# A two-layer transformer kernel: the row maxima of head group 0 moved out of a stretch of their own, half of them into the last batch of the first layer, half beside group 0's own exponentials

## The chip, the core and the metric

The kernel runs on one core of one Trainium2 chip. The metric is the device time of one execution in microseconds. Five engines work side by side and meet through semaphores: TensorE (PE: matmuls and transposes; PEld is its weight load), VectorE (DVE), ScalarE (ACT), GpSimd (POOL), and SyncE (SP), which here only issues DMA transfers.

## What is computed

`x` has 4 batches of 1024 tokens with 128 channels. Two layers follow one another.

```python
xn = _layernorm(x); x = x + _L0_attn_ref(xn, ...) + _L0_ffn_ref(xn, ...)   # linear attention, spiking FFN
xn = _layernorm(x); x = x + _L1_attn_ref(xn, ...) + _L1_ffn_ref(xn, ...)   # below
# _L1_attn_ref
x_norm = x * rsqrt(mean(x**2) + EPS) * norm_scale
q, k = apply_rope(x_norm @ Wq), apply_rope(x_norm @ Wk); v = x_norm @ Wv    # 16 heads of 8
scores  = q k^T / sqrt(8) + causal mask
weights = softmax(scores)                       # exact maximum of each row is taken off
out     = (weights v) @ Wo
# _L1_ffn_ref: x and the hidden layer are quantized to FP4 in blocks of 16 ahead of each product
```

## The kernel before

**Phase 1, the batches.** `batches` (L424) runs a software pipeline of five stages. In the stage `(a, b)` batch `a` goes through layer 0 and batch `b` through the end of its attention, its second normalization and the projections of layer 1. The last stage is `batch(None, 3, None)`: only batch 3 is left, so most engines have little to do. Its steps are: the numerators of the linear attention (L660), their division (L1530, L1531), the transposes (L561), `project` (L625), `add_attention` (L1517), `moments` (L1431 to L1440), two powers on POOL (L1227, L1232), the normalization to `xa` (L1574), its transposes (L561) and copies on ACT (L993), the products `qk1` (L633) and `v1` (L641), `rotate` (L1493, L1494 and, as the rotation's addition, L1498), and the split of q and k into three bf16 parts (`high_parts` on ACT, L1007 and L1008; `low_parts` on POOL, L1201, L1205, L1208). SP stores the parts in DRAM (`store_parts`) and loads them back as stacks of a head group (`load_stack`).

**Phase 2, the groups.** There are 16 groups of 4 heads of one batch. A group has 12 steps (`STEPS`): steps 0 to 3 are the first 512 rows, steps 4 to 11 the second. In a step PE makes pieces of scores (`score`, L755; 38 pieces in a group, 11 of them in steps 0 to 3), ACT takes their exponentials (L1137), POOL masks the diagonal ones (L1324), and PE multiplies them with v (`probs_v`, L780). The maxima must be there ahead of the scores, because the negated maximum is a row of the stacked operand: `score_max` (L744, PE) makes the scores of one head and 128 rows, `row_max` (L1612, DVE) reduces them. A group has 32 such units, numbered by block of rows `tb` and head; the width of a unit is 128 (`tb` + 1), so units 0 to 15 are 128 to 512 wide and 16 to 31 are 640 to 1024 wide. When 16 units are done, `split_m` (POOL, L1282 to L1286) splits the maxima in three bf16 parts, `turn_m` (PE, L764) turns them, `take_m` (ACT, L1060) copies them, and `load_m` (SP, L498) puts them into the stack; the first score of steps 0 and 4 waits for it (`m_in`).

While group n is at work, the maxima of group n + 1 are made beside it: `SHARE` says how much of their cost goes to each step (`units_of`). The input of the FP4 layer of the next group (`norm_x`, `fp4_x`, `end_x`, `turn_xq`, `take_xq`) is made there too, as are `gate_up` (L804), `fp4_h` and `down` (L823). For group 0 there is no group ahead. So all its 32 units, its FP4 input and the constants of `vg` stand between `phase1_over` and the first group, in the order written out by hand on each engine:

```python
for i in range(X_STEPS + 1): fp4_x(0, i)          # DVE, L1656 to L1659
for u in range(EARLY): row_max(0, u)
for u in range(EARLY):                            # PE, L849 to L854
    score_max(0, 0, u)
    if u == 19: turn_m(0, 0)
```

On POOL the `vg` memsets (L1249, L1253), `norm_x(0)` (L1272), `end_x(0)`, `norm_x(1)`, `split_m(0, 0)`, the zeros of the third stack (L1167, L1171, L1349) and `split_m(0, 1)` stand there.

## Time and profile before

| | |
|---|---|
| median of 3 runs (lowest, highest) | 947.85 us (946.84, 947.9) |
| the profiled execution | 949.35 us, its span 947.6 us |
| mean granted clock of TensorE | 0.941 |
| busy: PE, DVE, ACT, POOL | 767.7, 718.0, 494.2, 461.6 us |
| chain that ended last | PE 54%, DVE 18%, ACT 15%, issue 10%, POOL 3% |

The span runs from the first to the last instruction; the execution's own time is 1.75 us more. The granted clock is a share of full speed: 1.00 is 2.4 GHz, 0.50 is 1.2 GHz. "Issue" in the chain is time in which an engine waited for nothing that the profile shows.

### The profile page before, as it was taken

The page shows a single profiled execution, that of the slowest core. Times are in us where ns is not written, and L with a number is a line of the kernel's source. Part 1 is how long each engine was busy: PE and PEld are TensorE (multiplying, and loading weights), DVE is VectorE, ACT ScalarE, POOL GpSimd, SP SyncE. Part 2 cuts the span into 40 slices and gives each one's busy share as a digit, 9 for nine tenths or more (in the row PEclk, how much of TensorE's full clock was granted, in tenths as well). Part 3 has the DMA queues.
Part 4 walks back from the last instruction along what each step waited for, and adds up shares of the span by engine and source line. Part 5 has one row for each costly group of instructions (what it writes and reads, how often), then busy time and mean ns, then how long its engine had stood idle before and what let it go on. Part 6 is the DMA issues. An engine that isn't in the chain of part 4 may idle for free.

```text
span 947.6 us, 14530 instructions
## 1 busy us (share of the span) xinstructions
PE 767.7 (81%) x4843; PEld 390.7 (41%) x4843; DVE 718.0 (76%) x1748; ACT 494.2 (52%) x996; POOL 461.6 (49%) x677
## 2 busy tenths in 40 slices
PE   2649768777752799898898998888999989889887
PEld 1437546454541133343433433434344334343354
DVE  5795896969732988778788787787877877878733
ACT  0333324325201066666666766766666667666663
POOL 5422373453627445545455446455554564555422
PEclk9889979979967589999999999999999999999999
DMA  6100011020131222021020220220201202200002
GB/s 199 33 1 1 1 34 34 1 68 0 34 67 54 47 35 35 2 35 26 10 35 6 31 36 2 34 33 4 35 16 21 36 1 35 35 2 1 2 24 67
DMA packets 26905, 27.79 MB, mean 29 GB/s; under 512 B 3024, under 2 KB 20304, under 8 KB 26704
## 3 DMA queue, kind: packets, MB, share of 16 engines
q1 hardware_dynamic: 26832, 26.87, 14.1%
q8 instruction: 39, 0.64, 0.3%
q14 instruction: 34, 0.28, 0.1%
HBM read 18.08 MB, written 8.39 MB: 28 GB/s over the span
## 4 chain that ended last, share of the span: by engine, by line
PE 54%; DVE 18%; ACT 15%; issue 10%; POOL 3%; DVEq 0%; ACTq 0%; POOLq 0%
PE PC L780 14%; PE PB L755 11%; ACT area L1137 8%; PE PA L744 8%; PE PD L804 4%; PE PD L823 3%; PE PA L625 2%; PE PA L633 2%; ACT area L1087 2%; DVE area L1510 2%; DVE area L1478 2%; DVE PA L1612 2%; PE PA L587 1%; ACT area L1116 1%; PE PD L815 1%
## 5 line engine op out<-in xcount | busy, mean ns | idle before, releaser
L1612 DVE CUSTOM_DVE_ANT_0 PA<-PA,strip 128x896 f32<-128x896 f32 (+7 forms) x512 | 378.0, 782 | 65.7 <-PE PA L744 61.6
L1137 ACT ACTIVATE area<-PB 128x512 f32<-128x512 f32 (+1 forms) x512 | 284.8, 587 | 155.3 <-PE PB L755 154.9
L755 PE MATMUL PB<-area 99*128 99x512 bf16 (+3 forms) x768 | 216.6, 331 | 51.4 <-ACT area L1137 28.8
L744 PE MATMUL PA<-area 96*128 96x512 bf16 (+3 forms) x768 | 201.2, 338 | 30.7 <-DVE area L1612 28.3
L755 PEld LDWEIGHTS PB<-area 99*128 99x128 bf16 x768 | 66.4, 97 | 179.2 <-ACT area L1137 103.3
L1324 POOL TENSOR_SCALAR_AFFINE_SELECT area<-area 128x256 f32<-128x256 f32 x160 | 64.5, 407 | 130.8 <-ACT area L1137 129.5
L780 PE MATMUL PC<-area 128*32 128x512 f32 (+2 forms) x1152 | 126.2, 541 | 0.0
L744 PEld LDWEIGHTS PA<-area 96*128 96x128 bf16 x768 | 70.9, 99 | 100.6 <-DVE area L1612 60.4
L1324 POOL TENSOR_SCALAR_AFFINE_SELECT cossin<-cossin 128x512 f32<-128x512 f32 (+1 forms) x64 | 44.2, 691 | 121.1 <-ACT cossin L1137 121.1
L561 PE MATMUL PC<-ident,area 128*128 128x128 f32 x128 | 22.8, 307 | 68.0 <-DVE area L1510 37.6
L1612 DVE DVE_READ_ACCUMULATOR2_ANT area<- 128x1 f32 x512 | 73.0, 143 | 0.0
L1137 ACT ACTIVATE cossin<-PB 128x384 f32<-128x384 f32 (+1 forms) x96 | 50.2, 526 | 43.1 <-PE PB L755 42.5
L1186 POOL TENSOR_TENSOR area<-area 128x1024 f32<-128x1024 f32 x8 | 20.0, 2501 | 79.8 <-ACT area L983 79.8
L780 PEld LDWEIGHTS PC<-area 128*32 128x32 f32 x1152 | 27.7, 108 | 56.4 <-issue 40.6
L561 PEld LDWEIGHTS PC<-ident,area 128*128 128x128 f32 x128 | 16.0, 155 | 78.6 <-issue 58.4
L804 PE MATMUL PD<-w_gu,area 128*128 128x512 f32 (+3 forms) x128 | 48.4, 480 | 0.0
L633 PE MATMUL PA<-area,ws 128*128 128x512 f32 x64 | 40.4, 768 | 5.5 <-ACT area L993 5.5
L1665 DVE TENSOR_TENSOR x_all<-PD,x_all 128x256 f32<-128x256 f32 x16 | 6.8, 424 | 44.5 <-PE PD L823 44.5
L966 ACT ACTIVATE area<-PB 128x512 f32<-128x512 f32 x32 | 18.8, 588 | 40.8 <-PE PB L598 40.7
L1201 POOL TENSOR_TENSOR area<-area 128x512 bf16<-128x512 f32 x16 | 20.5, 1302 | 32.4 <-ACT area L1008 32.4
L607 PE MATMUL PB<-w_pf,area 128*128 128x128 f32 x256 | 30.2, 276 | 6.9 <-ACT area L968 6.9
L1374 DVE TENSOR_REDUCE area<-area 128x16 f32<-128x256 f32 (+2 forms) x33 | 22.1, 671 | 16.7 <-POOL area L1272 16.2
(154 smaller groups left out, 1298.9 us busy)
## 6 DMA issues: line engine op xcount, KB each, us to landing
qparts<-area SPq DMA_DIRECT2D x24, 128.0 KB, 2.4
kparts<-area SPq DMA_DIRECT2D x24, 128.0 KB, 2.4
area<-qparts SPq DMA_DIRECT2D x16, 192.0 KB
area<-kparts SPq DMA_DIRECT2D x16, 192.0 KB
x_all<-in SPq DMA_DIRECT2D x4, 512.0 KB, 4.1
area<-qparts SPq DMA_DIRECT2D x16, 128.0 KB
area<-kparts SPq DMA_DIRECT2D x16, 128.0 KB
out<-area SPq DMA_DIRECT2D x8, 256.0 KB, 2.3
```

The source lines that it names most:

```text
L561: last = tr(PC[:, i * P:(i + 1) * P], tile(i), ident[:, :])
L607: last = mm(PB[:, 0, i * P:(i + 1) * P], h0[:, f, i * P:(i + 1) * P], w_pf[:, f, :], start=(f == 0), stop=(f == FB - 1))
L633: last = mm(PA[:, 2 * (1 - z) + n, :], ws[:, 2 * z + n, :], xaT[:, c * W:(c + 1) * W], start=True, stop=True)
L744: last = mm(PA[:, max_bank(u) + s0 // 512, 0:sw], qst[par][0:KA, j, tb * P:(tb + 1) * P], kst[par][0:KA, j, s0:s0 + sw], start=True, stop= ...
L755: last = mm(PB[:, (BEFORE[k] + p) % 2, h * w:(h + 1) * w], kst[par][0:KM, HP[k] * p + h, s * P:(s + 1) * P], qst[par][0:KM, HP[k] * p + h, ...
L780: last = mm(PC[32 * j:32 * j + 32, off:W], vg[par][:, s, j, :], probs[k % SLOTS][:, j, off:W], start=(s == 0), stop=(k in (FIRST1 - 1, NS ...
L804: last = mm(PD[:, a0 - f0:a1 - f0], xqT[:, i * P:(i + 1) * P], w_gu[:, a0 - i * 2 * I1:a1 - i * 2 * I1], start=True, stop=True)
L823: last = mm(PD[:, i * P:(i + 1) * P], hT[:, i, m, :], w_d[:, m, :], start=(m == 0), stop=(m == IB - 1))
L1137: av(probs[k % SLOTS][:, hp * p:hp * (p + 1), off:W], PB[:, (BEFORE[k] + p) % 2, 0:hp * w].rearrange("p (h t) -> p h t", h=hp), ACT.Exp).t ...
L1324: nc.gpsimd.affine_select(out=pr, in_=pr, pattern=[[0, HG // nm], [1, P]], compare_op=ALU.is_ge, fill=0.0, base=0, channel_multiplier=-1). ...
L1374: return v.tensor_reduce(amax, src, AX_X, ALU.max, apply_absolute_value=True)
L1612: v.tensor_tensor_reduce(scores, scores, strip[:, T - w:T], 1.0, -3.4e38, ALU.add, ALU.max, mx[:, tb // CT, tb % CT, j:j + 1]).then_inc(ma ...
```

## The change

Of group 0's 32 units, 0 to 15 go into the last batch, together with `norm_x(0)`, the six steps of `fp4_x(0)`, `end_x(0)`, `split_m(0, 0)`, `turn_m(0, 0)`, `turn_xq(0)`, their copies and the constants of `vg`. There the units use the PSUM tiles PD and PB in turn (`max_rows`), two in flight instead of three or four. Units 16 to 31 go into steps 0 to 3 of group 0 (5, 5, 3, 3), followed by the first 8 units of group 1; the rest of group 1 is spread over steps 4 to 11 by `FSHARE`. `turn_m(0, 1)` comes after the last piece of step 3. The stacks of groups 0 and 1 are loaded right after batch 0's parts are stored. The low parts of the last half batch go into steps 0 to 2 of group 0 on POOL, and the zeros of the third stack are copied by three DMAs from the first.

```diff
+        OWN = CT * HG
+        LEAD = 8
+        own_of = [range(OWN + sum([5, 5, 3, 3][:k]), OWN + sum([5, 5, 3, 3][:k + 1])) for k in range(CT)]
+        FSHARE = [12, 4, 7, 4, 10, 11, 9, 6]
...
+        def units_in(n, k):
+            if n == NG - 1:
+                return []
+            if n > 0:
+                return [(n + 1, u) for u in units_of[k]]
+            own = [(0, u) for u in own_of[k]] if k < CT else []
+            return own + [(1, u) for u in (range(LEAD) if k == CT - 1 else first_of[k])]
+        def max_rows(n, u):
+            if n == 0 and u < OWN:
+                return PD[:, :] if u % 2 else PB[:, 0, :]
...
@@ SP
+            for b in range(B - 1):
+                store_parts(b)
+                if b == 0:
+                    sp.wait_ge(stacks_set, 2)
+                    sp.wait_ge(parts_out, 1 + 96 * NCH)
+                    load_stack(0, 0)
+                    sp.wait_ge(stage_in, 96)
+                    load_stack(1, 1)
-            load_stack(0, 0)
+            load_m(0, 0, 0)
             store_parts(B - 1)
-            load_m(0, 0, 0)
-            load_stack(1, 1)
             def sp_group(n, par, first, final):
                 if first:
-                    sp.wait_ge(stacks_set, 4)
+                    load_m(n, par, 1)
+                    sp.wait_ge(parts_out, 1 + 96 * NCH * B)
+                    for dst, src, row in ((qst[2], qst[0], 6 * D), (kst[2], kst[0], 6 * D), (kst[2], kst[0], KA)):
+                        end = KA if row < KA else P
+                        sp.dma_start(dst[row:end, :, :], src[row:end, :, :]).then_inc(third_set, 16)
+                    sp.wait_ge(third_set, 48)
@@ PE, last batch
+                if a is None:
+                    pe.wait_ge(stage_in, 96)
+                    pe.wait_ge(drive_ready, 1 + NCH * B)
+                    for u in range(8):
+                        score_max(0, 0, u)
...
                     turn_xa(b, 0)
+                    if a is None:
+                        for u in range(8, 10):
+                            score_max(0, 0, u)
...
                     qk1(b, 0, 0)
...
+                    if a is None:
+                        for u in range(10, 14):
+                            score_max(0, 0, u)
                     v1(b, 0)
                     qk1(b, 0, 1)
+                    if a is None:
+                        for u in range(14, OWN):
+                            score_max(0, 0, u)
...
                     qk1(b, 1, 0)
+                if a is None:
+                    turn_m(0, 0)
+                    turn_xq(0)
@@ PE, group
+                    if e == BEFORE[CT] - 1 and first:
+                        pe.wait_ge(gu_taken, 2)
+                        turn_m(0, 1)
@@ ACT, last batch
                     take_xa(b, 1)
+                    if a is None:
+                        act.wait_ge(xq_turned, 1)
+                        take_m(0, 0)
+                        take_xq(0)
                     high_parts(b, 0)
@@ ACT, group
-                    if p == 5:
+                    if p == (BEFORE[CT] - 1 if first else 5):
                         take_m(n, 1)
@@ POOL, last batch
+                if a is None:
+                    pool.wait_ge(num_ready, 1 + NCH * B)
+                    norm_x(0)
+                    fill_v(range(2))
+                    load_v(0, 0)
...
+                if a is None:
+                    end_x(0)
+                    split_m(0, 0)
+                    norm_x(1)
                 if b is not None:
                     low_parts(b, 0)
@@ POOL, group
+                    if first and k == 0:
+                        low_difference(B - 1, 1)
+                    if first and k == 1:
+                        low_sum(B - 1, 1)
+                    if first and k == 2:
+                        low_rest(B - 1, 1)
+                    if first and k == 3:
+                        split_m(0, 1)
+                        pool.wait_ge(parts_ready, 1 + 2 * NCH * B)
+                        fill_v((2,))
@@ DVE, last batch
                     moments(b, mean2[:, bass.ds(b * TT, TT)], var2, ve2, var2_ready)
+                if a is None:
+                    for u in range(4):
+                        fp4_x(0, u)
+                        row_max(0, u)
...
+                if a is None:
+                    for u in range(4, 8):
+                        if u <= X_STEPS:
+                            fp4_x(0, u)
+                        row_max(0, u)
...
-                if b is not None:
+                if a is None:
+                    for u in range(8, 14):
+                        row_max(0, u)
+                    rotate(b, 0, lambda: [row_max(0, u) for u in range(14, OWN)])
+                elif b is not None:
                     rotate(b, 0)
```

What moved on PE at the end of the last batch. L633 is `qk1`, L641 `v1`, L744 `score_max`, L755 `score`. Before, from the first transposes of `xa` to the first units:

```order
L561 MATMUL PC<-ident,area 128x128 x4
L633 MATMUL PA<-area,ws 128x512 x2
L641 MATMUL PB<-ws_v,area 128x128 x4
L633 MATMUL PA<-area,ws 128x512 x2
L561 MATMUL PC<-ident,area 128x128 x4
L633 MATMUL PA<-area,ws 128x512 x4
L641 MATMUL PB<-ws_v,area 128x128 x4
L744 MATMUL PA<-area 128x128 x4
```

The same stretch in the change, where L596 are the transposes, L668 `qk1`, L676 `v1`, L795 `score_max`, L815 `turn_m` and L846 `turn_xq`:

```order
L596 MATMUL PC<-ident,area 128x128 x4
L795 MATMUL PB<-area 128x384
L795 MATMUL PD<-area 128x384
L668 MATMUL PA<-area,ws 128x512 x2
L795 MATMUL PB<-area 128x384
L795 MATMUL PD<-area 128x384
L795 MATMUL PB<-area 128x512
L795 MATMUL PD<-area 128x512
L676 MATMUL PB<-ws_v,area 128x128 x4
L668 MATMUL PA<-area,ws 128x512 x2
L795 MATMUL PB<-area 128x512
L795 MATMUL PD<-area 128x512
```

Four units stand ahead of `v1(b, 0)` and of the second `qk1`, each behind a `row_max` of DVE, and two ahead of the next transposes.

On PE at the end of step 3 of group 0, the change has this (L806 is `score`, L831 `probs_v`); the first 512-wide L806 behind `turn_m` is the first score of step 4:

```order
L806 MATMUL PB<-area 128x128 x4
L795 MATMUL PA<-area 128x512 x6
L795 MATMUL PA<-area 128x128 x4
L795 MATMUL PA<-area 128x256 x4
L831 MATMUL PC<-area 32x512 x4
L831 MATMUL PC<-area 32x384 x4
L815 MATMUL PD<-identb,area 12x128 x4
L806 MATMUL PB<-area 128x512
```

Before, no transposes of maxima stand there:

```order
L755 MATMUL PB<-area 128x128 x4
L744 MATMUL PA<-area 128x512
L780 MATMUL PC<-area 32x512 x4
L780 MATMUL PC<-area 32x384 x4
L755 MATMUL PB<-area 128x512
```

The last three own units, eight units of group 1 and `turn_m` have come between the last score of the first half and the first of the second; the transposes stood five pieces earlier.

## Rows read from the trace of the kernel before

**Rows 1.** The chain of waits, us 250 to 345: start, us, what.

```profile
274.26 14.65 issue
...
306.95 1.59 POOL area L1272 x2
```

**Rows 2.** Instructions in order of time, last batch: start, us, engine, line, idle before.

```profile
270.30 1.65 POOL L1227 TENSOR_TENSOR rs<-area,half 128x8 f32<-128x8 f32 x1 [6.42 <-DVE area L1440]
...
277.47 3.78 PE L633 MATMUL PA<-area,ws 128*128 128x512 f32 x4 [0.69 <-ACT area L993]
...
281.36 0.69 DVE L1493 TENSOR_TENSOR area<-PA,cossin 128x512 f32<-128x512 f32 x1 [4.72 <-PE PA L633]
...
291.29 1.23 DVE L1498 TENSOR_TENSOR area<-area 128x1024 f32<-128x1024 f32 x1
```

**Rows 3.** The same view: the first wide unit, the first score of group 0, `gate_up`.

```profile
317.74 0.87 DVE L1612 CUSTOM_DVE_ANT_0 PA<-PA,strip 128x640 f32<-128x640 f32 x1
...
333.70 0.15 PEld L755 LDWEIGHTS PB<-area 99*128 99x128 bf16 x1
...
334.59 2.07 PE L804 MATMUL PD<-w_gu,area 128*128 128x512 f32 x2
```

**Rows 4.** Busy time by stretch; PEclk is the granted clock.

```profile
core 0: us, PE busy (x) PEld busy (x) DVE busy (x) ACT busy (x) POOL busy (x), PEclk, DMA share, GB/s
317.70:335.00 17.30, 14.84 (x40) 3.62 (x41) 16.68 (x35) 1.39 (x3) 7.56 (x10) 0.50 0.43 67
333.70:345.00 11.30, 11.06 (x60) 4.77 (x60) 9.34 (x39) 7.34 (x15) 4.16 (x12) 0.80 0.40 55
345.00:370.70 25.70, 22.51 (x152) 8.81 (x148) 21.51 (x44) 17.51 (x35) 15.85 (x23) 1.00 0.03 9
371.40:409.00 37.60, 33.89 (x237) 14.91 (x236) 30.70 (x83) 25.12 (x52) 19.90 (x34) 1.00 0.14 23
```

**Rows 5.** Groups by line and shape on VectorE, us 371.4 to 484.4: busy us, mean ns.

```profile
L1612 DVE CUSTOM_DVE_ANT_0 PA<-PA,strip 128x1024 f32<-128x1024 f32 x12 | 14.6, 1257 | 0.0
...
L1612 DVE CUSTOM_DVE_ANT_0 PA<-PA,strip 128x640 f32<-128x640 f32 x12 | 9.8, 858 | 0.4
...
L1612 DVE CUSTOM_DVE_ANT_0 PA<-PA,strip 128x256 f32<-128x256 f32 x12 | 4.8, 467 | 0.0
L1612 DVE CUSTOM_DVE_ANT_0 PA<-PA,strip 128x128 f32<-128x128 f32 x13 | 3.6, 314 | 2.6 <-PE PA L744 2.6
...
L1380 DVE SCALAR_TENSOR_TENSOR area<-area 128x256 f32<-128x256 f32 x3 | 1.3, 426 | 0.1
```

**Rows 6.** Instructions in order of time, TensorE alone, group 0, start of group 1.

```profile
343.33 1.71 PE L780 MATMUL PC<-area 128*32 128x512 f32 x16
344.98 0.39 PE L755 MATMUL PB<-area 99*128 99x512 bf16 x1
...
370.69 0.39 PE L755 MATMUL PB<-area 99*128 99x512 bf16 x1
```

**Rows 7.** Instructions in order of time: group 0's second-half maxima turned, copied, sent.

```profile
339.19 0.39 PE L764 MATMUL PD<-identb,area 128*12 128x128 bf16 x4
...
340.27 0.57 ACT L1060 ACTIVATE area<-PD 12x512 bf16<-12x512 bf16 x1
...
340.86 0.76 SPq L498 DMA_DIRECT2D area<-area  x1
```

**Rows 8.** DMA issues of the whole span: KB, us from issue to landing.

```profile
qparts<-area SPq DMA_DIRECT2D x24, 128.0 KB, 2.4
...
w_q<-in SPq DMA_DIRECT2D x1, 64.0 KB, 2.1
```

**Rows 9.** Instructions in order of time: additions on VectorE and GpSimd beside one another.

```profile
253.10 2.32 DVE L1498 TENSOR_TENSOR area<-area 128x1024 f32<-128x1024 f32 x1
...
291.31 3.33 POOL L1205 TENSOR_TENSOR area<-area 128x512 f32<-128x512 bf16 x2
...
299.52 2.27 POOL L1205 TENSOR_TENSOR area<-area 128x512 f32<-128x512 bf16 x2
```

More of the change, by code:

```diff
@@ L316, in build @@
         stage_in = sem("stage_in")
+        third_set = sem("third_set")
         vg_ready = sem("vg_ready")
@@ L516, in sp_group @@
                     load_stack(n + 2, (par + 2) % NST)
-                load_m(n, par, 1)
+                if not first:
+                    load_m(n, par, 1)
                 if not final:
@@ L866, in after @@
                         gate_up(n, 0)
-                    if e == 4:
+                    if e == 4 and not first:
                         pe.wait_ge(gu_taken, 3 * n + 1)
@@ L1485, in spikes, with rotate @@
                 dve.wait_ge(spikes_added, q + 1)
-            def rotate(b, c):
+            def rotate(b, c, between=None):
                 q = NCH * b + c
@@ L1495, in rotate @@
                                     ALU.mult).then_inc(rope_taken, 1)
+                    if z == 0 and between is not None:
+                        between()
                 dve.wait_ge(rope_taken, 1 + 2 * (q + 1))
```

138 lines of the change are left out of this document (64 added, 74 removed).

## The prediction

> **What bounds the kernel now.** I read the busy table first, then the time by stretch, then the chain of waits, then the timeline around the join of the two phases. A group in the middle is full: 37.6 us with PE busy 33.9 and DVE 30.7 [rows 4], and fifteen groups repeat that. Nothing in the change touches them. The join is different. The rotation's last addition ends at 291.29 + 1.23 = 292.5 [rows 2], and the first score of group 0 starts at 333.7 [rows 3]. For those 41.2 us the exponentials stand still. The chain there goes through POOL's parts, its memsets and `norm_x`, which ends at 308.5 [rows 1], then the six FP4 steps and the 32 units of `row_max` one after another. In the last batch, in contrast, DVE has holes: it waits 4.72 us for `qk1` [rows 2], and the chain has 14.65 us that it can't name [rows 1].
>
> **The change, part by part.** Times are on the scale of the trace before.
>
> *1. The stretch goes.* Minus 41.2 us. What stood in it must be paid in parts 2 to 4 or be hidden.
>
> *2. The last batch becomes longer.* After `moments` (270.2) DVE does four FP4 steps and four units of 128. The longest step takes 0.43 and a unit of 128 0.31 [rows 5]; starts lie about 0.08 closer than that, as the read of the accumulator runs beside the next. I count 1.4 for the four steps and 1.0 for the units: 2.4 to 2.5. POOL's power, for which DVE waits anyway, covers 1.7 (270.3 to 271.95 [rows 2]), so 0.8 shows. Behind it two steps and four units of 256 (0.39 each [rows 5]; with two in flight I add 0.3) take 2.4 against the 1.7 of a second such power: 0.7 more. `xa` is late by 1.5. Then PE has units 10 to 13 ahead of `v1` and of the second `qk1`. DVE can't do 10 to 13 while `qk1` runs (3.78 us at the half clock [rows 2]), since PE makes them behind it; four units of 384 and 512, 0.5 to 0.65 each between the rows for 256 and 640 [rows 5], are 2.3 us on PE's path. Units 14 and 15 between the halves of `rotate` add 1.3 to DVE, and `turn_m` waits for them and for POOL's split (five small operations, about 1.4) ahead of the last `qk1`. Followed along PE, ACT and DVE, `v1(b, 0)` starts near 284.7 where it was 281.0, the first addition ends near 292.2 (287.7), the last `qk1` at 294.1, the last addition at 296.9 instead of 292.5: **plus 4.4**. That holds with PE back at the full clock by 285, as it was before; at the half clock it is 6.5, and with less handshake 2.9.
>
> *3. Group 0's first half.* It took 345.0 - 333.7 = 11.3 us [rows 3, 6]. Now the score comes first and unit 16 behind it (0.9). Sixteen wide units took 17.1 us, 317.74 to 334.9 [rows 3], with PE at 0.50 and 14.84 of 17.30 us busy [rows 4]. Their bare time on DVE is less: from 0.86 to 1.26 us by width [rows 5], 1.06 in the mean, less 0.08, times sixteen: 15.6. To it come six FP4 steps of group 1 (0.43 for the longest [rows 5], 1.9 for all) and two `gate_up` that stand between units on PE: 2.07 us at the half clock [rows 3], half that at the full one, against one unit that DVE has in hand; 0.9 to 3.2 for both. So 18.4 at the full clock, and up to 22.2 at the half. PE has little to do here, and waits in short turns for DVE, as it did in the stretch that stayed at 0.50. I take 19.6. Then the maxima's way: after the last own unit PE still makes group 1's lead (1.3), `probs_v` of 512 (1.65 from start to start [rows 6]) and of 384 (three quarters, 1.25), `turn_m`, the copy (0.39, 0.57 [rows 7]) and the transfer. The transfer's landing isn't shown: it was issued at 340.86 [rows 7] and the score that needs it started at 344.98 [rows 6] behind other work, so at most 4.1; the issue alone is 0.76. I take 2.2, between the landings of the small transfers (2.1 for 64 KB, 2.4 for 128 [rows 8]). That is 7.5 us at the full clock, 11 at the half; I take 8.9. DVE has only the eight lead units to cover it (2.5), so it idles some 6 us. First half: 0.9 + 19.6 + 8.9 = 29.4, **plus 18.1**.
>
> *4. Its second half.* 25.7 us, DVE busy 21.5, PE 22.5 [rows 4]. By the shares, DVE had 16.2 us of units there and now has 20.2 (24 units instead of 17): busy 25.5. PE gets 1.4 more. If DVE's old idle time of 4.2 stayed, 29.7; if PE's work alone counts, 27.1. I take 28.0: **plus 2.3**.
>
> *5. What costs nothing.* POOL's low parts of the last half batch (three pairs of operations like the middle one's 2.27 us [rows 9]) lie in steps 0 to 2, and `split_m(0, 1)` behind them. I place their end near 314, and the last own unit near 317: about 3 us of cover. SP's early stack loads wait behind batch 0's stores; the next store is some 60 us away. The copies for the third stack and its load are due only when group 1 begins (354); stores, copies and load end near 340 by the transfers' rates in this trace, 14 us early. ACT's first exponentials wait for `high_parts` (1.2 us), inside the 0.9 and the first unit.
>
> POOL's subtraction took 3.33 us beside the DVE addition and 2.27 alone, and that addition took 2.32 instead of 1.23 [rows 2] beside POOL [rows 9]. Now `norm_x(1)` may meet the first addition, and the moved parts the FP4 steps: 1.1 us each time at most, most of it behind other waits; it is in the bounds, not in the sum. The Trainium skill (GPSIMD Engine Reference, Key points) says that GpSimd shares its SBUF interfaces with VectorE, with contention for DVE instructions that have two SBUF inputs or a two-port mode. By that rule the trace agrees for the addition, and `row_max`, with one input in PSUM, would leave the moved parts alone, which keeps their 3 us of cover.
>
> **Sum.** -41.2 + 4.4 + 18.1 + 2.3 = -16.4. The profiled execution took 949.35, so 932.95; it lies 1.5 above the median of 947.85, and against that median the sum gives **931.5**.
>
> **The rivals.**
>
> *A. The full clock holds through the join* (2.9, 26.5, 27.1 in place of 4.4, 29.4, 28.0): -41.2 + 2.9 + 15.2 + 1.4 = -21.7, 926.2. For it: the last `qk1` products before the stretch ran fast enough for the addition to end at 292.5. Against: at the full clock PE has about 10 us of work in the first 18 of group 0.
>
> *B. The half clock and every handshake show* (6.5; 1.4 + 22.2 + 11 = 34.6; 29.7): -41.2 + 6.5 + 23.3 + 4.0 = -7.4, 940.5. For it: the stretch at 0.50 with PE busy 86% [rows 4]. The Trainium skill (TensorE: Matmul & The Clock Gate, "A second HAM failure mode: psum-queue depth-cycling") tells of a kernel whose PE idles briefly and often between groups of matmuls on PSUM banks in turn, so that its clock goes back and forth. The alternation of units and `row_max` is of that kind; by that rule it comes out near B.
>
> *C. Slower: all of group 0 runs at the half clock.* PE's 33.9 us of a group [rows 4] become 67.8, the own units 14.4, and 4 us of the maxima's way are idle: 86 us from 297 on, end at 383 instead of 370.7, 12.5 us slower, 960. It turns to a loss once about 70% of the group's matmul work runs at 1.2 GHz. Against it: in the same group before, the clock was back early (0.80 over the first 11.3 us, 1.00 behind [rows 4]).
>
> *D. It doesn't start earlier.* If the first exponentials hung on something else of the old stretch (POOL's masks behind its parts, or a stack transfer), the units would go in but the start stay: within 2 us of 947.9. For it: the chain ran through POOL up to 308.5 [rows 1]. Against: in the new order only two masks stand behind `low_parts(b, 0)`, and they are wanted in step 3.
>
> **How the numbers follow.** Forecast 0.60, A 0.15, B 0.17, C 0.04, D 0.04. Forecast, A and B are faster; D gives 0.02 to "same" and 0.01 to either side, C is slower: faster 0.93, same 0.02, slower 0.05. About 0.2%, 1.9 us, is what a measurement can tell from none. The range takes A's value and nearly all of B: 925.5 to 940; left out are C, D and B's far end.
>
> **What would show it.** Parts 1 and 2: the last addition near 297 and the first score right behind it. Part 3: step 4's first score near 326, with 5 to 7 us of idle DVE ahead of it; under A it is near 323, under B near 332, and the granted clock of that stretch says which. Part 4: group 1's first score near 354. All later groups 37.6 us apart. Wrong it would be if step 4 begins past 335, if the groups are no longer 37.6 us apart, or if POOL's split waits for the moved parts.

## The result, and the profile after

The changed kernel took 935.34 us (median of 4 runs, 934.9 to 937.08) where the kernel before took 947.75 (946.84 to 947.9) beside it: a ratio of 0.9874, 95% interval 0.9857 to 0.9892, a gain of 12.4 us. The forecast was 931.5, so the direction and the range hold and the gain is 4 us short. The profiled execution took 935.27, which is its median; that of before lay 1.6 above its own, so the two spans (947.6 and 933.5) differ by 14.1.

From the page of the kernel after, the busy times and the granted clock in 40 slices:

```profile
PE 759.6 (81%) x4843; PEld 387.7 (42%) x4843; DVE 720.8 (77%) x1748; ACT 494.4 (53%) x996; POOL 456.0 (49%) x674
...
PEclk9898979989969699999999999999999999999999
```

PE is busy 8 us less for the same matmuls, since fewer of them run at the half clock; the 12th and the 14th slice, the beginning of the last batch and the first half of group 0, are where it still falls most (0.6).

The next rows are DVE's, in the last batch and at the beginning of group 0, from the timeline of the kernel after (start, us, engine, line, operation; in brackets the idle time before it and what ended it). L1659 normalizes `xa`, L1574 is the rotation's addition, L1697 is `row_max`, and L1448 to L1460 are the steps of `fp4_x`.

```profile
273.88 3.06 DVE L1659 TENSOR_SCALAR area<-x_all,mean,area 128x128 f32<-128x128 f32 x8
...
294.15 1.23 DVE L1574 TENSOR_TENSOR area<-area 128x1024 f32<-128x1024 f32 x1
296.46 0.83 DVE L1697 CUSTOM_DVE_ANT_0 PA<-PA,strip 128x640 f32<-128x640 f32 x1 [1.08 <-PE PA L795]
...
302.32 1.00 DVE L1450 TENSOR_SCALAR area<-area 128x16 f32<-128x16 f32 x1
303.23 0.95 DVE L1697 CUSTOM_DVE_ANT_0 PA<-PA,strip 128x768 f32<-128x768 f32 x1
...
305.60 1.11 DVE L1458 TENSOR_SCALAR area<-area 128x256 int32<-128x256 int32 x1
306.74 1.13 DVE L1460 TENSOR_SCALAR area<-area 128x256 f32<-128x256 f32 x1
...
312.84 1.10 DVE L1697 CUSTOM_DVE_ANT_0 PA<-PA,strip 128x896 f32<-128x896 f32 x1 [1.72 <-PE PA L795]
...
317.49 1.23 DVE L1697 CUSTOM_DVE_ANT_0 PA<-PA,strip 128x1024 f32<-128x1024 f32 x1
```

The last addition ends at 295.4, and group 0's own sixteen units take until 318.6. Three operations of `fp4_x` last 1.0 to 1.1 us each, and one unit waits 1.72 us for PE.

PE in the same timeline. L806 is `score`, L795 `score_max`, L855 `gate_up`.

```profile
295.63 0.38 PE L806 MATMUL PB<-area 99*128 99x512 bf16 x1 [1.96 <-DVE area L1574]
...
296.12 1.07 PE L855 MATMUL PD<-w_gu,area 128*128 128x512 f32 x2
...
309.71 1.92 PE L855 MATMUL PD<-w_gu,area 128*128 128x192 f32 x4
...
326.29 0.60 PE L806 MATMUL PB<-area 99*128 99x512 bf16 x1 [2.87 <-DMA area<-area]
...
328.07 1.49 PE L855 MATMUL PD<-w_gu,area 128*128 128x384 f32 x2
```

The first score stands 0.2 us behind the last addition; before, 41.2 us lay between them [rows 2, 3]. Step 4 begins at 326.3, where before it began 11.3 us after the first score [rows 3, 6] and now 30.7. The maxima's way into step 4 is in the chain of waits, in order of time (start, us, what):

```profile
320.23 2.98 PE PC L831 x16
323.21 0.23 PE PD L815 x4
...
323.46 0.59 ACT area L1115
...
324.07 2.17 DMA area<-area
```

L831 is `probs_v`, L815 `turn_m`, L1115 `take_m`. The whole way lies open: `probs_v`, then the transpose, the copy and a transfer of 2.17 us. Busy times by stretch (start:end, length, the five engines, PEclk is the granted clock, last the DMA share and GB/s), for comparison with [rows 4]:

```profile
269.00:295.60 26.60, 17.89 (x60) 8.34 (x60) 20.16 (x61) 4.84 (x15) 11.53 (x14) 0.76 0.00 1
295.60:302.60 7.00, 5.82 (x26) 2.12 (x26) 5.73 (x14) 4.98 (x10) 6.84 (x9) 1.00 0.00 1
302.60:309.60 7.00, 2.64 (x9) 0.88 (x9) 6.93 (x12) 1.09 (x2) 5.45 (x7) 0.73 0.41 112
309.60:318.70 9.10, 6.48 (x23) 2.79 (x22) 7.38 (x15) 1.68 (x3) 3.46 (x4) 0.69 0.15 41
318.70:326.30 7.60, 4.59 (x27) 1.49 (x27) 2.60 (x18) 0.59 (x1) 4.62 (x11) 0.72 0.28 77
...
326.30:356.60 30.30, 25.70 (x155) 9.83 (x156) 25.21 (x56) 17.70 (x35) 12.07 (x18) 0.94 0.37 69
```

Of the four rows of the first half (the second to the fifth), the first, 295.60 to 302.60, is the one in which PE and DVE both work through most: 5.82 and 5.73 of 7.00 us. In the next, 302.60 to 309.60, DVE is busy 6.93 of 7.00 us, but 3.2 of them are the three long steps; ACT, whose exponentials the own units were to stand beside, works 1.09 us. From 318.70 to 326.30 all engines have holes.

The phase before the last batch varies from execution to execution: in the profiled ones here the second moments of the last batch (the end of `moments`) were ready at 266.9 to 274.3. So I count each kernel from that point. All from the timelines, in us; "own units" runs from the first score to the last of units 16 to 31, "way" from there to step 4's first score, "second half" from there to group 1's first score.

| kernel | moments to last addition | to first score | own units | way | second half | moments to group 1 |
|---|---|---|---|---|---|---|
| before | 22.3 | 41.2 | (in the stretch) | 11.3 for the first half | 25.7 | 100.5 |
| after | 26.3 | 0.2 | 23.1 | 7.6 | 30.3 | 87.5 |
| e1_fp4_late | 26.3 | 0.3 | 20.3 | 7.5 | 30.3 | 84.7 |
| e2_turn_early | 26.4 | 0.2 | 23.4 | 5.3 | 28.6 | 83.9 |
| e3_small_low | 26.3 | 0.2 | 22.0 | 7.9 | 30.4 | 86.8 |
| e4_clock_fill | 26.3 | 0.3 | 21.9 | 8.0 | 29.5 | 86.0 |
| e5_serial | 26.3 | 16.4 | (in the 16.4) | 20.1 for the first half | 30.3 | 93.1 |
| e6_lead0 | 25.1 | 0.3 | 23.1 | 5.2 | 34.5 | 88.2 |
| e7_behind | 23.0 | 10.4 | 23.4 | 7.7 | 30.2 | 94.7 |
| e8_both | 26.3 | 0.3 | 20.2 | 5.2 | 28.6 | 80.6 |
| e9_serial_m_first | 25.4 | 16.1 | (in the 16.1) | 13.1 for the first half | 31.2 | 85.8 |
| e10_both_fill | 26.3 | 0.3 | 20.5 | 5.2 | 28.6 | 80.9 |

From group 1's first score to the end it is 576.9 us in both kernels, with groups 37.67 apart (37.66 before). The four terms add up to 4.0 - 41.0 + 19.4 + 4.6 = -13.0; the other 1.1 of the spans' difference lies ahead of the anchor, in the part that varies. Two kernels whose order is the same up to a point also differ there by 1.2 us in these single executions: from the moments to the last addition the changed kernel took 26.3 and e6 25.1.

One line of the kernel before has to be read with the 41.2 us of its stretch, DVE's first instruction behind the last addition:

```profile
308.67 0.42 DVE L1374 TENSOR_REDUCE area<-area 128x16 f32<-128x256 f32 x1 [16.15 <-POOL area L1272]
```

For 16.15 of the 41.2 us DVE stood idle for POOL, whose queue had the low parts, the memsets and `norm_x(0)` in this order (low parts until 304.3, `norm_x(0)` until 308.5). Then came 1.9 us of FP4 steps, 7.1 of units 0 to 15 (310.6 to 317.7) and 16.0 of units 16 to 31.

### The profile page after: what moved, and what is told of

Same layout as the page of the kernel before. It is cut to its first block, busy times and chain, and to the rows that moved or that the text cites. A ratio compares the mean times of both kernels' runs of the same rounds, so it can differ in the third digit from the quotient of the medians.

```text
span 933.5 us, 14532 instructions
## 1 busy us (share of the span) xinstructions
PE 759.6 (81%) x4843; PEld 387.7 (42%) x4843; DVE 720.8 (77%) x1748; ACT 494.4 (53%) x996; POOL 456.0 (49%) x674
## 4 chain that ended last, share of the span: by engine, by line
PE 56%; DVE 18%; ACT 15%; issue 9%; POOL 2%; DMA 0%; DVEq 0%; ACTq 0%; POOLq 0%
PE PC L831 15%; PE PB L806 11%; ACT area L1196 8%; PE PA L795 7%; PE PD L855 4%; PE PD L874 3%; PE PA L660 3%; PE PA L668 3%; DVE PA L1697 2%; PE PA L622 2%; ACT area L1144 2%; DVE area L1586 2%; DVE area L1552 2%; ACT area L1175 1%; DVE area L1505 1%
## 5 line engine op out<-in xcount | busy, mean ns | idle before, releaser
L1697 DVE CUSTOM_DVE_ANT_0 PA<-PA,strip 128x640 f32<-128x640 f32 (+3 forms) x496 | 370.6, 789 | 72.4 <-PE PA L795 68.8
L806 PE MATMUL PB<-area 99*128 99x512 bf16 (+3 forms) x768 | 217.0, 332 | 56.6 <-ACT area L1196 29.8
L795 PE MATMUL PA<-area 96*128 96x512 bf16 (+1 forms) x752 | 192.1, 331 | 16.4 <-DVE area L1697 16.3
L806 PEld LDWEIGHTS PB<-area 99*128 99x128 bf16 x768 | 66.8, 97 | 184.3 <-ACT area L1196 102.3
L831 PE MATMUL PC<-area 128*32 128x512 f32 (+2 forms) x1152 | 127.6, 546 | 0.0
L795 PEld LDWEIGHTS PA<-area 96*128 96x128 bf16 x752 | 69.2, 99 | 78.9 <-DVE area L1697 40.0
L596 PE MATMUL PC<-ident,area 128*128 128x128 f32 x128 | 22.8, 307 | 64.3 <-DVE area L1586 40.7
L1697 DVE DVE_READ_ACCUMULATOR2_ANT area<- 128x1 f32 x512 | 72.4, 141 | 0.0
L1245 POOL TENSOR_TENSOR area<-area 128x1024 f32<-128x1024 f32 x8 | 19.9, 2485 | 80.6 <-ACT area L1038 80.6
L831 PEld LDWEIGHTS PC<-area 128*32 128x32 f32 x1152 | 27.9, 109 | 57.4 <-issue 41.8
L855 PE MATMUL PD<-w_gu,area 128*128 128x512 f32 (+3 forms) x128 | 48.9, 485 | 0.0
L596 PEld LDWEIGHTS PC<-ident,area 128*128 128x128 f32 x128 | 16.0, 155 | 74.7 <-issue 61.0
L668 PE MATMUL PA<-area,ws 128*128 128x512 f32 x64 | 37.0, 707 | 4.9 <-ACT area L1048 4.8
L642 PE MATMUL PB<-w_pf,area 128*128 128x128 f32 x256 | 30.2, 276 | 6.9 <-ACT area L1023 6.9
L1364 POOL TENSOR_TENSOR area<-area 128x704 f32<-128x704 f32 x16 | 26.9, 1680 | 16.5 <-ACT area L1144 16.5
L642 PEld LDWEIGHTS PB<-w_pf,area 128*128 128x128 f32 x256 | 29.4, 192 | 10.0 <-issue 5.5
```

The lines of the kernel that those rows point to most:

```text
L596: last = tr(PC[:, i * P:(i + 1) * P], tile(i), ident[:, :])
L642: last = mm(PB[:, 0, i * P:(i + 1) * P], h0[:, f, i * P:(i + 1) * P], w_pf[:, f, :], start=(f == 0), stop=(f == FB - 1))
L668: last = mm(PA[:, 2 * (1 - z) + n, :], ws[:, 2 * z + n, :], xaT[:, c * W:(c + 1) * W], start=True, stop=True)
L795: last = mm(max_rows(n, u)[:, s0:s0 + sw], qst[par][0:KA, j, tb * P:(tb + 1) * P], kst[par][0:KA, j, s0:s0 + sw], start=True, stop=True)
L806: last = mm(PB[:, (BEFORE[k] + p) % 2, h * w:(h + 1) * w], kst[par][0:KM, HP[k] * p + h, s * P:(s + 1) * P], qst[par][0:KM, HP[k] * p + h, ...
L831: last = mm(PC[32 * j:32 * j + 32, off:W], vg[par][:, s, j, :], probs[k % SLOTS][:, j, off:W], start=(s == 0), stop=(k in (FIRST1 - 1, NS ...
```

## The experiments

Each is the changed kernel with one edit, unless said otherwise. Those with a few runs of their own carry intervals of 0.3 to 0.7%, so between two of them the table's stretches say more than the ratio, which only says how the whole stands to the kernel before. Each row of the table is one execution, so differences of about 1 us in it are not firm.

**e1_fp4_late: the FP4 steps of group 1 behind step 3's own units.** Question: do they lie on the path of the own units, and for how much.

```diff
-if not final and k >= XV_STEP and ix <= X_STEPS:
+if not final and k >= XV_STEP and ix <= X_STEPS and not (first and (k < 3 or k == 3 and z < 8)):
```

> Edit: the six FP4 steps of group 1 move from step 1 of group 0 to the end of step 3, behind the own units, where DVE waited 5.95 us for the next score. My theory (the order on DVE sets when the own units end, and with them step 4): the units end 4.4 us earlier than 318.7 (1.9 of bare steps and 2.5 that three of them took longer beside POOL), step 4 starts near 322 instead of 326.3, group 1 near 352.2 instead of 356.6, time near 931 (4.2 us less than 935.3). Rival (TensorE's half clock sets the pace): the units end at most 1.5 us earlier, time 934 or more. Rival (the whole of DVE's work in group 0 bounds it): step 4 earlier, but group 1 starts less than 1 us earlier.

Measured 932.96 us (928.08 to 937.17); ratio 0.9827, interval 0.9796 to 0.9858. The own units took 20.3 us instead of 23.1, and way and second half stayed. The steps are on the path; the gain is 2.8, less than the 4.2 of DVE time that went. In this execution the second own unit waited 1.70 us for PE, 1.3 more than in the changed kernel's, since the first `gate_up` ran at the half clock (1.93 us against 1.07); with those 1.3 the gain would be 4.1.

**e2_turn_early: `turn_m` of the second half ahead of `probs_v` of steps 0 and 1.**

```diff
 # in step 3 of group 0, ahead of the probs_v of k - LAG - 1 and k - LAG
+if first and k == CT - 1:
+    pe.wait_ge(gu_taken, 2)
+    turn_m(0, 1)
 # behind the last score of step 3
-if e == BEFORE[CT] - 1 and first:
-    pe.wait_ge(gu_taken, 2)
-    turn_m(0, 1)
```

> Edit: the transposes of the second half's maxima stand ahead of the products with v of steps 0 and 1 on PE, not behind them. My theory: these products (3.05 us at the half clock, 320.16 to about 323) leave the way of the maxima; the transfer is issued about 2.5 us earlier, step 4 starts near 323.5 instead of 326.3, time 932.6 (2.7 less). Rival (DVE's work bounds group 0 as a whole): step 4 earlier by 2.7, group 1 by less than 1, time 934.5. Rival (the transfer, not PE, is the long part of the way): no change.

Measured 933.75 us (931.08 to 935.12); ratio 0.9849, 0.9829 to 0.9869. The timeline of PE in this kernel:

```profile
322.27 0.48 PE L815 MATMUL PD<-identb,area 128*12 128x128 bf16 x3 [0.20 <-POOL area L1356]
...
322.65 2.88 PE L831 MATMUL PC<-area 128*32 128x512 f32 x13
325.92 0.39 PE L806 MATMUL PB<-area 99*128 99x512 bf16 x1 [0.39 <-DMA area<-area]
...
326.86 0.81 PE L855 MATMUL PD<-w_gu,area 128*128 128x384 f32 x2
```

`probs_v` now runs beside copy and transfer, and PE idles 0.39 us ahead of step 4 instead of 2.87. That gives 2.3 on the way. It gives 1.7 more in the second half, and that is the clock behind the gap: `gate_up` takes 0.81 us, at the full clock, where it was 1.49 at the half, and from the first to the fourth score of step 4 it is 2.2 us (325.9 to 328.1) where it was 3.9 (326.3 to 330.2). The stretch from step 4 to group 1 went at a granted clock of 1.00 here and 0.94 in the changed kernel.

The own units took 23.4 us here against 23.1, although the first `gate_up` ran at the half clock (1.92 us) and DVE waited 1.68 us for the second unit. The FP4 steps made up for it, for they met POOL's operations at other moments:

```profile
305.28 0.73 DVE L1450 TENSOR_SCALAR area<-area 128x16 f32<-128x16 f32 x1
...
307.08 1.15 DVE L1454 SCALAR_TENSOR_TENSOR area<-area 128x256 f32<-128x256 f32 x1
```

With the third, L1458 at 0.37, they lost 1.4 us here and not the 2.5 of the changed kernel. What POOL costs them differs from execution to execution.

**e3_small_low: POOL's low parts of the last half batch on 8 columns instead of 512.** The rest of these low parts is left out of the computation, so the scores of batch 3's second half are not the reference's. Question: was it POOL that made the FP4 steps long?

```diff
+def n(b, c): return 8 if (b, c) == (B - 1, 1) else W
...
-tt(hm[:, z, :], parts[:, c, z, 1, :], hi[z], ALU.add)
+tt(hm[:, z, 0:n(b, c)], parts[:, c, z, 1, :][:, 0:n(b, c)], hi[z][:, 0:n(b, c)], ALU.add)
```

> Edit: the three pairs of POOL operations that make the low parts of the last half batch work on 8 of 512 columns; the rest of these low parts is left out. Nothing else moves. My theory: in steps 0 to 2 of group 0 the FP4 steps on DVE that took 1.00, 1.11 and 1.13 us go back to 0.18 to 0.29, the own units end 2.4 us earlier, time 933 (2.4 less). Rival (the two engines don't disturb one another, the steps were long because they waited for operands): the three steps stay long, time unchanged at 935.3.

Measured 938.28 us (934.8 to 938.38); ratio 0.9891, 0.9871 to 0.9912. DVE's timeline of this kernel, the same three steps and the wait for the second own unit:

```profile
299.17 0.83 DVE L1700 CUSTOM_DVE_ANT_0 PA<-PA,strip 128x640 f32<-128x640 f32 x1 [1.61 <-PE PA L795]
...
303.92 0.17 DVE L1453 TENSOR_SCALAR area<-area 128x16 f32<-128x16 f32 x1
...
306.41 0.28 DVE L1461 TENSOR_SCALAR area<-area 128x256 int32<-128x256 int32 x1
306.73 0.29 DVE L1463 TENSOR_SCALAR area<-area 128x256 f32<-128x256 f32 x1
```

The steps are back at 0.17, 0.28 and 0.29: it was POOL, and it cost 3.24 - 0.74 = 2.5 us of DVE. The own units are only 1.1 us earlier. The second of them waited 1.61 us here against 0.38 in the changed kernel, since the first `gate_up` fell on the half clock in this execution (1.84 us against 1.07); that takes 1.2 of the 2.5 back. The medians show nothing of it (938.28 against 935.34, the wrong way), so this run settles the steps' duration and not the worth of removing it.

**e4_clock_fill: two matmuls whose result nobody reads ahead of each own unit of steps 0 to 2**, so that PE has fewer gaps.

```diff
+for _ in range(2 if first and m == 0 and k < 3 else 0):
+    mm(PC[:, :], identb[:, :], qst[0][:, 0, 0:W], start=True, stop=True)
 score_max(m, m % NST, u)
```

> Edit: two idle bf16 matmuls of 512 columns into the unused tile PC ahead of each of group 0's own units in steps 0 to 2 (13 units, 26 matmuls, 0.22 us each at the full clock), to keep TensorE busy. Their result is overwritten. Rival to my theory (the half clock costs several us in the first half): the granted clock stays 1.00 from 296 to 316, the own units end 3 us earlier, time 932. My theory (DVE sets the pace, the half clock costs about 1 us at the second gate_up): clock 1.00, units end within 1.5 us of 318.7, time 934 to 935.5.

Measured 938.6 us (936.77 to 940.27) beside 950.1 for the kernel before on this chip; ratio 0.9887, 0.986 to 0.9914. The windows of this kernel:

```profile
298.00:305.00 7.00, 6.26 (x31) 3.04 (x33) 4.61 (x10) 4.30 (x8) 6.84 (x8) 1.00 0.00 0
305.00:312.00 7.00, 4.72 (x24) 1.96 (x22) 6.90 (x15) 1.97 (x4) 5.64 (x7) 1.00 0.42 112
312.00:320.60 8.60, 5.73 (x28) 2.54 (x28) 8.15 (x17) 1.78 (x4) 3.87 (x5) 0.92 0.17 44
```

The granted clock was 1.00, 1.00 and 0.92 where the changed kernel had 1.00, 0.73 and 0.69, and the own units took 21.9 instead of 23.1. DVE's wait for PE at the second `gate_up` fell from 1.72 us to 0.45, which is what the half clock was worth there. But the first two units waited 1.52 and 0.81 us for PE with the extra matmuls ahead of them, 0.9 more than in the changed kernel, and the FP4 steps met POOL more luckily (0.97, 1.15 and 0.37 us for three of them, 1.6 lost instead of 2.5). So the 1.2 us are not shown to be the clock's; e10 is the cleaner test. DVE is busy 19.7 of the 22.6 us of these rows.

**e5_serial: units 16 to 31 in a row between the last batch and the first score**, with `turn_m` and the split where the kernel before has them, and units 0 to 15 as in the change. Question: what is it worth that own units and exponentials run side by side?

```diff
-own = [(0, u) for u in own_of[k]] if k < CT else []
+own = []
 # PE and DVE, behind the last batch
+for u in range(OWN, EARLY): score_max(0, 0, u)       # row_max(0, u) on DVE
```

> Edit: units 16 to 31 of group 0 are no longer beside its exponentials; they stand between the last batch and the first score, as before the change, with their split ahead of the group and transposes and copy where the other groups have them. The first half stays in the last batch, the lead of 8 in step 3. My theory (beside its own exponentials the second half's maxima are paid in full, since DVE sets the pace and the exponentials wait for it): the first score moves from 295.6 to about 312.5, step 4 starts near 324 (11.5 later) without any wait for the maxima, that is 2 us earlier than in the change, time 933 or up to 935.5. Rival (the overlap saves the 11.3 us that the first half's exponentials took, as the change intends): step 4 starts 5 us or more later than 326.3, time 940 or more.

Measured 940.26 us (938.69 to 944.91); ratio 0.9931, 0.9908 to 0.9953: 5.6 us worse from the anchor, where I had expected it to be level or a little better. Before the side-by-side order gets the credit, the wait ahead of step 4 has to be read. PE and SP of this kernel:

```profile
323.57 1.82 SPq L511 DMA_DIRECT2D qparts<-area  x3
...
327.37 0.77 SPq L533 DMA_DIRECT2D area<-area  x1
```

```profile
321.66 1.71 PE L831 MATMUL PC<-area 128*32 128x512 f32 x16
329.66 0.61 PE L806 MATMUL PB<-area 99*128 99x512 bf16 x1 [6.29 <-DMA area<-area]
```

The maxima were copied at 316.4. Their transfer (L533) was issued at 327.4: in SP's queue it stood behind the stores of the last half batch (L511), and these waited for POOL's low parts, which ended at 323.5. PE idled 6.29 us for it. That is a fault of my order of SP's queue and says nothing about the units, hence e9.

**e9_serial_m_first: e5 with that transfer ahead of the stores.**

```diff
-store_parts(B - 1)
+store_parts(B - 1, range(1))
+load_m(0, 0, 1)
+store_parts(B - 1, range(1, NCH))
 # in the group
-load_m(n, par, 1)
```

> Units 16 to 31 in a row between the last batch and the first score, as in e5_serial, but SP issues the second half's maxima transfer of group 0 ahead of the stores of the last half batch instead of behind them. In e5_serial the own units ended at 311.0 and the maxima were copied at 316.4, but their transfer was issued at 327.4 behind the stores, which waited for POOL's low parts, and PE stood 6.3 us idle ahead of step 4 (329.7). Theory 'overlap is worth little, the queue made e5 slow': step 4 starts about 6 us earlier, when PE has done step 3 (near 323.5 on that scale), the time from the end of moments to group 1's first score falls from 93.1 to about 87, level with the change (87.5): 934 to 936. Rival 'the overlap of own units and exponentials itself saves 5 us': the wait moves elsewhere (POOL's low parts late for the stores and the third stack, or exponentials), and it stays above 91: 938 to 941.

Measured 932.61 us (929.95 to 938.57); ratio 0.9833, 0.9798 to 0.9867. The same two engines:

```profile
316.82 0.77 SPq L533 DMA_DIRECT2D area<-area  x1
324.46 1.82 SPq L511 DMA_DIRECT2D qparts<-area  x3
```

```profile
310.45 0.63 PE L807 MATMUL PB<-area 99*128 99x512 bf16 x1
...
323.56 0.39 PE L807 MATMUL PB<-area 99*128 99x512 bf16 x1
```

The first score is 15 us later than in the changed kernel, and step 4 is not late: from the last addition to step 4 it is 29.2 us here and 30.9 there, to group 1 60.4 and 61.2. **The first score's time by itself decides nothing.** Units in a row (16.1 to 16.4 us) and then steps 0 to 3 (13.1), in which the maxima's way disappears, are as short as the change's order, both side by side plus a bare way. That holds against the change as it stands. In e8 below, where the FP4 steps and the bare way are out of the side-by-side order, it is 25.7 us from the last addition to step 4, 3.5 less than here, and the ratio is 0.978 against 0.9833.

The second half took 31.2 us here, 2.6 more than in e2 and e8, although PE enters it without a gap and at the full clock. POOL's low parts come later in this order, DVE waits 1.23 us for POOL (until 330.5), PE waits for DVE behind it, and the next `probs_v` runs at a lower clock (0.68 from 333.6 to 339.0): 3.19 us, where e2 took 1.92 for the same sixteen products.

```profile
335.24 3.19 PE L832 MATMUL PC<-area 128*32 128x512 f32 x16
```

So the order in a row isn't free of new waits either, and what it would give without them was not run.

**e6_lead0: `LEAD = 0`**, no units of group 1 between the last own unit and step 4, so that `turn_m` comes sooner.

```diff
-LEAD = 8
+LEAD = 0
```

> Edit: LEAD = 0, so no unit of group 1 stands behind the own units in step 3; they are spread over steps 4 to 11 with the others. My theory: PE comes 1.3 us earlier to the products with v, step 4 starts near 325, but DVE idles 8 us instead of 6 and has 2.5 us more to do in steps 4 to 11, where it sets the pace: group 1 starts near 357.8, time 936.5 (1.2 more). Rival (the way of the maxima is all that counts, DVE has room later): time 934 (1.3 less).

Measured 939.57 us (937.52 to 940.63) beside 950.1; ratio 0.9895, 0.9868 to 0.9921. The way shrank from 7.6 to 5.2, and the second half, which got the eight units, grew from 30.3 to 34.5. In sum it is 0.7 worse by the anchors, of which 1.2 better lies in the last batch, where nothing was edited; from the last addition on it is 1.9 worse, and the medians, each against the kernel before beside it, say the same (10.5 us of gain for 12.4), though the intervals overlap. The lead units are cheap where they stand, in DVE's idle time.

**e7_behind: units 10 to 15, the split and the transposes behind the last batch's products instead of between them.**

```diff
-for u in range(10, 14): score_max(0, 0, u)           # ahead of v1(b, 0)
-for u in range(14, OWN): score_max(0, 0, u)          # behind qk1(b, 0, 1)
+for u in range(10, OWN): score_max(0, 0, u)          # behind v1(b, 1); DVE: behind rotate(b, 1)
```

> Edit: in the last batch units 10 to 15 stand behind all products of phase 1 (PE) and behind the second rotation (DVE); the split, transposes and copies of the first half's maxima follow them. My theory (their place between the products costs less than the wait for the maxima's way): the last addition ends near 291.5 instead of 295.4, but six units (3.8 us), the split (1.5), transposes, copy and transfer (3.2) follow, so the first score starts near 300 instead of 295.6, time 939.5. Rival (units ahead of the products in PE's order are the dear part): the first score starts no later than 295.6, time 935 or less.

Measured 943.5 us (941.37 to 947.59) beside 950.1; ratio 0.9947, 0.9925 to 0.9969, and 7.2 us worse from the anchor. The last addition comes 3.3 earlier, and the first score 10.4 behind it, for PE shows two bare waits there:

```profile
303.25 0.59 PE L811 MATMUL PD<-identb,area 128*12 128x128 bf16 x4 [2.89 <-POOL area L1353]
...
307.50 0.59 PE L802 MATMUL PB<-area 99*128 99x512 bf16 x1 [3.03 <-DMA area<-area]
```

Between the products, six units and the whole way of the first half's maxima (split, transpose, copy, transfer) cost 3.3 us; behind them 10.4 (0.7 of it because POOL's split stood behind the first half's low parts, which ended at 301.8, and the last of the units at 301.1).

**e8_both: e1 and e2 together.**

> Edit: both the FP4 steps behind the own units and the transposes ahead of the products with v. My theory: the two gains add up (4.2 and 2.7), step 4 starts near 319.5, group 1 near 350, time 928.5. Rival (they share a cover, or DVE's work in steps 4 to 11 bounds): less than 5 us together, time 930.5 or more.

Measured 929.4 us (927.85 to 933.51) beside 950.1; ratio 0.978, 0.9751 to 0.9809. From the anchor 80.6 us: 6.9 less than the changed kernel, where e1 gave 2.8 and e2 3.6, so they add. This is the best version found, 2.2% below the kernel before. PE shows the way without its gap; DVE shows what is left, its waits behind the two `gate_up`, which ran at the half clock (1.86 and 1.92 us):

```profile
326.28 0.39 PE L806 MATMUL PB<-area 99*128 99x512 bf16 x1 [0.32 <-DMA area<-area]
```

```profile
304.19 0.83 DVE L1697 CUSTOM_DVE_ANT_0 PA<-PA,strip 128x640 f32<-128x640 f32 x1 [1.63 <-PE PA L795]
...
315.25 1.10 DVE L1697 CUSTOM_DVE_ANT_0 PA<-PA,strip 128x896 f32<-128x896 f32 x1 [1.66 <-PE PA L795]
```

**e10_both_fill: e8 with e4's matmuls.**

> e8_both with the two idle matmuls of e4_clock_fill ahead of each own unit of steps 0 to 2. In e8_both both gate_up of group 0 still ran at the half clock (1.86 and 1.92 us) and DVE stood 1.6 us behind each. Theory 'what is left in the own phase is PE's clock': granted clock 1.00 through the own units, own phase 17.5 to 18.5 instead of 20.2, end of moments to group 1 near 78.5 instead of 80.6, 927 to 928. Rival 'the idle matmuls cost on PE's queue what the clock gives': 80 to 82, within 1 us of e8_both (929.4).

Measured 931.2 us (928.18 to 934.0) beside 949.45; ratio 0.9814, 0.9785 to 0.9842; 80.9 from the anchor, 20.5 for the own units against 20.2. The rival's account held: the clock rose (0.91 in the mean from 297.1 to 316.7, 0.77 in e8's own units), and it bought nothing. The stall for the second `gate_up` fell to 0.49, but at the beginning DVE waited twice for PE, 1.90 and 2.11 us, with the extra matmuls in the queue and the first `gate_up` still at 2.02:

```profile
298.72 0.83 DVE L1699 CUSTOM_DVE_ANT_0 PA<-PA,strip 128x640 f32<-128x640 f32 x1 [1.90 <-PE PA L795]
301.73 0.83 DVE L1699 CUSTOM_DVE_ANT_0 PA<-PA,strip 128x640 f32<-128x640 f32 x1 [2.11 <-PE PA L795]
```

## Why the prediction was right, and where it was off

*Part 1, the stretch goes: right.* 41.2 became 0.2. But the first score's earlier start is worth nothing by itself: e9 puts 16 us of the stretch back and loses nothing against the change. The prediction's own terms said so, had I added them: sixteen units in a row (17.1) and the old first half (11.3) are 28.4, and the interleaved first half was put at 29.4 (measured 30.7). What the change really saves is the other part of the stretch, the 25.2 us ahead of unit 16: POOL's parts and constants, the FP4 input and units 0 to 15, which move into the last batch's holes or behind the first score. e7 shows it from the other side: with only six of those units and the maxima's way moved back out, behind the products, 7.2 of the 13.0 us are gone. How the saving divides was not tested. The largest piece of the 25.2 us is DVE's 16.15 of idle time behind POOL's queue, more than the whole gain of 13.0; the FP4 steps and units 0 to 15 are 9.1 of DVE's time, and their place in the last batch costs 4.0. So another account of the gain stands open, which the prediction didn't have: `norm_x(0)` ahead of POOL's low parts and memsets, with all 32 units left in a row. By these rows (an estimate from them) it could take off up to 16 us less what POOL's parts would then hold up. No run has that order.

*Part 2, the last batch: right.* Plus 4.0 measured, 4.4 said. The last addition ended at 295.4; "near 297" was counted from moments at 270.2, which here came 1.1 earlier. Units 10 to 15 and the maxima's way in their place between the products are the 3.3 us between e7 and the change. One term was hidden in it: the normalization of `xa` (L1659) took 3.06 us instead of 2.14 beside `end_x` on POOL (below).

*Part 3, group 0's first half: mechanism right, two sizes off.* 30.7 instead of 29.4. The own units took 23.1 (with the first score) instead of 20.5. This is one of the two terms that were mis-sized, and in it the price of the FP4 steps: 1.9 us for all six by rows from where POOL leaves them alone. Three of them cost 3.24 in the changed kernel, 2.5 more (e3); in e2 it was 1.4 more, in e4 1.6. I had the contention in view, priced it at 1.1 a time, and left it out of the sum with the argument that the moved parts meet `row_max`, which has one input in PSUM; `row_max` was indeed undisturbed (0.95 at 303.23), but the FP4 steps meet them too, and the sentence named them without a term. (What it calls POOL's subtraction of 3.33 us, L1205, is an addition; nothing hangs on it.) The maxima's way was shorter than put, 7.6 for 8.9, with `probs_v` at the half clock (2.98); its transfer took 2.17, where I chose 2.2 out of "at most 4.1". DVE idled 5.95 ahead of step 4, as forecast (5 to 7), and step 4 began at 326.3 ("near 326").

*Part 4, the second half: off by 2.3, the larger miss.* 30.3 instead of 28.0, outside the 29.7 that I gave as an upper bound. That bound held DVE's idle time and PE's work at their old rates. What was missing is that PE enters step 4 after 2.87 us of idle time and makes its first 4 us at the half clock (granted 0.51 and 0.56, rows in the last section; `gate_up` 1.49). The forecast had the gap (DVE's 5 to 7 us of idle time, a way of 8.9) and priced nothing behind it. e2 and e8, which enter with a gap of 0.3 to 0.4 us, took 28.6 at a clock of 1.00: without the gap the term is 0.6 from what I said.

*Part 5, costs nothing: right for the queues.* The low parts ended at 315.6, the last own unit at 318.6: 3.0 us of cover, as said. The stores behind them kept L533 from nothing (issued at 324.07, its data ready then). e5 shows how near that was: in another order the same stores held it for 11 us. The low parts did cost something on DVE, the 2.5 above.

*The sum.* Off by +0.2 in the stretch, -0.4 in the last batch, +1.3 in the first half, +2.3 in the second: 3.4, so -13.0 instead of -16.4. That is 3.4 of the 4 us between the forecast and the median; the other 0.4 to 0.6 is less than the runs differ among themselves.

*The rivals.* A (full clock, 926.2) did not come: the granted clock was 0.50 from 306 to 309, as its "against" had it. Even filled up (e4, e10), it gives 1.2 us in the own units at most, and in the better order nothing. B (940.5) had the right mechanism in part 4 and in the second `gate_up` (1.92 us at the half clock, 1.72 of DVE's waiting), and the result lies between forecast and B. C and D did not come: the first score followed the last addition by 0.2, and the second half's mean clock was 0.94.

## What to carry to other kernels

When work moves beside other work, add up the order it replaces with the work merely put in a row: if that sum is no longer than the interleaved one, the gain lies elsewhere, in what left the path altogether. Here the side-by-side order was ahead of the row, by 3.5 us up to step 4, only once the FP4 steps and the bare way were out of it (e8 against e9). Ask first what the idle time in the stretch waits for: DVE's 16.15 us belonged to POOL's queue and not to the maxima. Behind the last operation of such a phase, send the short chain with a transfer at its end first (here a transpose, a copy and 2.2 us of transfer) and put the long matmuls behind it; here that also kept PE from entering the next phase at the half clock. And ask of each DMA that others wait for what is queued ahead of it: six stores that were themselves waiting held one small transfer for 11 us.

## What the runs showed of the hardware

**Some instructions of VectorE and GpSimd wait for one another's end.** From the timeline of the changed kernel, a single POOL operation of the pair at L1259 and the one of the split that meets the addition at 288.95 (1.23 us, L1574):

```profile
302.11 1.17 POOL L1259 TENSOR_TENSOR area<-area 128x512 bf16<-128x512 f32 x1
```

```profile
289.06 1.20 POOL L1356 TENSOR_TENSOR area<-area 128x16 bf16<-128x16 f32 x1
```

POOL's ends at 302.11 + 1.17 = 303.28, and DVE's operation on 16 columns, started at 302.32, at 303.32. Without POOL beside it it takes 0.17. The other way round, POOL's operation on 16 columns (0.22 us elsewhere) starts at 289.06 and ends at 290.26, 0.08 behind the addition's end at 290.18. In both cases the small operation's length is the remainder of the large one, so it is a wait and not a slower rate. Kinds of DVE instruction that met it here: TENSOR_SCALAR from SBUF to SBUF, TENSOR_TENSOR with both inputs in SBUF, and SCALAR_TENSOR_TENSOR on SBUF (1.15 us in e2, 0.43 without POOL); `row_max` and RECIPROCAL did not. The Trainium skill (SBUF — State Buffer, "Who interferes with whom") says that the shared ports are an exclusive lock which the first holds for its whole instruction, and it names tensor_scalar among the operations that take it; the trace agrees, with these four ends. By that rule, as an estimate, three FP4 steps beside POOL would have been priced at up to 1.15 us each for the rest of POOL's operation (2.29 us for two), 3.4 together, where they cost 2.5.

**The granted clock after a short gap.** The windows of the changed kernel behind the start of step 4:

```profile
326.30:328.00 1.70, 1.70 (x5) 0.81 (x6) 0.63 (x3) 0.92 (x2) 0.00 (x0) 0.51 0.96 265
328.00:330.00 2.00, 2.00 (x6) 0.88 (x6) 1.14 (x4) 0.31 (x2) 0.00 (x0) 0.56 0.97 229
```

PE idles 2.87 us ahead of them, and works at 0.51 and 0.56 for about 4 us; in e2 and e8 it idles 0.39 and 0.32 us in the same place, and the clock is 1.00. The third `gate_up`, a few operations behind the first score of step 4, tells the two cases apart in every changed kernel of the table:

| kernels | PE idle ahead of step 4 | `gate_up` behind it |
|---|---|---|
| after, e1, e3, e4, e6, e7 | 2.86 to 2.93 us | 1.48 to 1.49 us |
| e5 | 6.29 us | 1.49 us |
| e2, e8, e10 | 0.32 to 0.50 us | 0.81 us |
| e9 | none | 0.81 us |

The level before the gap doesn't decide it: the granted clock from the last own unit to step 4 was 0.72 in the changed kernel and 0.66 in e4, which then ran at the half clock, and 0.58 and 0.59 in e2 and e8, which didn't. So the gap right ahead goes with the difference. All of it is one place in one kernel; no run shows it elsewhere.

**The first `gate_up` of group 0** ran at the full clock in the profiled executions of the changed kernel and of e6 (1.07 us in both) and at the half in those of four more kernels with the same order up to that point (1.92 in e2, 1.93 in e1, 1.84 in e3, 1.86 in e8). It moves DVE's wait for the second own unit from 0.38 to between 1.61 and 1.70 us. Together with the changing price of the FP4 steps beside POOL, this is why the own units of single executions can't be compared to better than about 1 us. What decides the clock there stays open.
